# A graph layer and a quantised dense layer in one kernel: GpSimd's output rows wait for the mixing matrix, and centred rows get a buffer of their own

## The chip, the core and the metric

The kernel runs on one core of a Trainium2 chip. The core has five engines with queues of their own: TensorE (PE, matmuls and transposes, results in PSUM), VectorE (DVE), ScalarE (ACT), GpSimd (POOL, which works on SBUF only) and SyncE (SP, which here issues every DMA). They meet only through semaphores. The metric is the device time of one execution in microseconds; smaller is better.

## What is computed

The input x is 64 graphs of 128 nodes with 512 features, float32; `adj` is a 128 x 128 mask of edges. After both sublayers the input is added again:

```python
x = x + _L0_gnn_ref(_layernorm(x), adj, W_lang, W_grav, W_V, W_O, gate_logit, log_sigma)
x = x + _L0_ffn_ref(_layernorm(x), rhs)
# gnn: z_l = h W_lang^T, z_g = h W_grav^T, v = h W_V^T
A_l = maximum(zn zn^T, 0) * not_eye                  # zn: z_l, rows normalised
A_g = exp(-d2 / (2 sigma^2)) * not_eye               # d2: distances of rows of z_g
K = w_l * row_stochastic(A_l * mask) + (1 - w_l) * row_stochastic(A_g * mask)
out = (K v) W_O^T
# ffn: rows quantised to int8 range by their own largest value
acc = q_lhs @ q_rhs                                  # acc * lhs_scale * rhs_scale
```

## The kernel before

A tile is four graphs (G = 4), so there are T = 16 tiles, numbered 0 to 15. Features are four chunks of 128 (C = 4). Float32 products are made of three products of a high and a low part: ScalarE copies a PSUM result as the high part (`y_hi`, `v_hi`, `hT_hi`, `kT_hi`), VectorE subtracts it from the result for the low part (`y_lo`, ..., L679), and TensorE multiplies hi by hi, hi by lo and lo by hi (L306). A prologue combines the weights: ml and mg from W_lang and W_grav, wvo from W_V and W_O.

The work is a software pipeline. Every engine runs the function `body(i)` for i = 0 and 1 and then in a hardware loop for i = 2 to 14; the last step, i = 15, is written out. Step i does these things for three tiles at once:

- for tile i: the products y ("yl" chunks 0 to 3, then "yg" 0 to 3), v, and the half Gram matrices;
- for tile i - 1: the norms, the edges and the mixing matrix `kmat`, its transposes `kT`, K v, the first residual x1, its statistics and centred rows, quantisation q, its transposes `qT` and the four ffn products;
- for tile i + 1: layernorm (statistics, then rows h) and the transposes `hT`;
- for tile i - 2: the output rows y on GpSimd, and their store.

TensorE's order in a step is: finish the Gram matrices (L412), yl0, yl1, norms (L422, L428), yl2, yl3, yg0, yg1, the transposes of `kmat` (L437), yg2, yg3, K v for four graphs, v for four graphs, half Grams (L402), q transposes of the first half (L457), transposes of h (L354), q transposes of the second half, four ffn products (L465). Results go into a ring of six PSUM banks in this order, and a product waits until the bank's last content has been read: v of graph 0 takes the bank of yg2, v of graph 2 that of K v of graph 0.

VectorE's order is: low parts of hT, statistics of tile i + 1 (L691 to L697), norms (L801 to L809), rows 0 and 1 of h (L711), `y_lo` of yl0, language edges (L814, L818), `y_lo` of yl1, gravity edges (L824, four instructions, both inputs in SBUF), `mix` (`deg` L831 to `kmat` L842), `y_lo` of yl2, yl3, yg0, yg1, `kT_lo`, rows 2 and 3 of h (L711), `y_lo` of yg2, yg3, then `x1_rows` of two halves (L855, statistics, `ve` L697, `neg_mean` L860), `scales`, low parts of v and the rows of q, and `qT_rows` (L887).

ScalarE centres the x1 rows (`center`, L602), rounds them (`q_round`, L607), and at the end of the step scales the ffn products into y (`ffn_rows`, L613). Before the change `cen_of = y_of`: centred rows lie in the buffer y, the same in which the output rows are made. So `center` waits until the former tile's y has been stored (L600).

GpSimd makes powers of small tensors (`rstd1_rows` L1022, `inverse_norms` L1036, `rstd2_rows` L1041) and the output rows:

```python
for g in range(G):
    pool.wait_ge(ffn_out, G * t + g + 1)
    nc.gpsimd.tensor_tensor(y[:, g, :], y[:, g, :], rhs_scale[:], ALU.mult).then_inc(ffn_scaled, 1)
    pool.wait_ge(ffn_scaled, G * t + g + 1)
    nc.gpsimd.tensor_tensor(y[:, g, :], y[:, g, :], x1[:, g, :], ALU.add).then_inc(y_ready, 1)
```

These eight instructions read x1 of their tile, so `x1_rows` of the next tile waits for `y_ready`, graph by graph (L853). In GpSimd's order they stand between `inverse_norms` and `rstd2_rows`. `y_rows` first runs in step 2; those of tile 14 run in the tail.

SP stores tile i - 2 when `y_ready` says that its four rows are there (L269), and then, when the x1 rows of tile i - 1 are done, loads tile i + 2 (L273).

Of the kernel before, what the change touches and what calls it, by code (L numbers as in the profile page):

```python
# [13 lines left out]
P = 128  # L14
G = 4
# [37 lines left out]
def adj_gnn_ffn_kernel(nc, x, adj, w_lang, w_grav, w_v, w_o, gate_logit, log_sigma, ffn_rhs, out):  # L53
    B, N, D = x.shape
# [7 lines left out]
    LAST = T - 1  # L62
# [9 lines left out]
    with ExitStack() as ctx:  # L72
        def sb(name, shape, dt=F32):
            return ctx.enter_context(nc.sbuf_tensor(name, shape, dt))

        def sem(name):
            return ctx.enter_context(nc.semaphore(name))
# [29 lines left out]
        q = sb("q", [P, G, D], BF16)  # L107
        qT = sb("qT", [P, G, C, N], BF16)
        y = sb("y", [P, G, D])

        def x1_of(t):
            return h if isinstance(t, int) and t == LAST else x1

        def y_of(t, g):
            return xr[:, (LAST - 2) % XRING, g, :] if isinstance(t, int) and t == LAST else y[:, g, :]

        def q_scale_of(t):
            return q_scales[:, 1 if isinstance(t, int) and t == LAST else 0]

        cen_of = y_of  # L120
        gm = sb("gm", [P, G, N])
        e_raw = sb("e_raw", [P, G, N])
        ae = sb("ae", [P, 2 * G, N])
# [30 lines left out]
        def bank(name, k=0):  # L154
            return ring[BANK[(name, k)]]
# [28 lines left out]
        aes_ready, k_ready = sem("aes_ready"), sem("k_ready")  # L184
# [4 lines left out]
        ffn_out, ffn_scaled, y_ready, last_y_ready, stored = (sem(n) for n in ("ffn_out", "ffn_scaled", "y_ready", "last_y_ready", "stored"))  # L189
# [48 lines left out]
        def steps(eng, body):  # L238

            body(0)  # L240
            body(1)
            with eng.Fori(2, LAST) as i:
                body(i)
# [283 lines left out]
        def _(act):  # L527
# [68 lines left out]

            def center(t, half):
                act.wait_ge(neg_mean_ready, 2 * t + half + 1)
                if half == 0 and not (isinstance(t, int) and t in (0, LAST)):
                    act.wait_ge(stored, 16 * t)  # L600
                for g in (2 * half, 2 * half + 1):
                    nc.scalar.activation(cen_of(t, g), x1_of(t)[:, g, :], ACT.Identity, bias=neg_mean[:, g:g + 1]).then_inc(cen_ready, 1)  # L602

# [4 lines left out]
                                         bias=magic[:]).then_inc(qround_ready, 1)  # L608

            def ffn_rows(t, half):  # L610
                for g in (2 * half, 2 * half + 1):
                    act.wait_ge(ffn_done, G * t + g + 1)
                    nc.scalar.activation(y[:, g, :], bank("ffn", g)[:], ACT.Copy, scale=q_scale_of(t)[:, g:g + 1]).then_inc(ffn_out, 1)  # L613
# [16 lines left out]
            def body(i):  # L630
                prev = not (isinstance(i, int) and i == 0)
                t = i - 1
                y_and_k(i)
                if prev:
                    center(t, 0)
                v_out(i, 0)
                if prev:
                    center(t, 1)
                    q_round(t, 0)
                v_out(i, 1)  # L640
                if prev:
                    q_round(t, 1)
                v_out(i, 2)
                v_out(i, 3)
                half_gram_copy(i, 0)
                half_gram_copy(i, 1)
                for k in range(C):
                    act.wait_ge(hT_done, C * (i + 1) + k + 1)
                    hi_part(hT_hi[:, k, :], bank("hT", k)[:]).then_inc(hT_hi_out, 1)
                if prev:  # L650
                    ffn_rows(t, 0)
                    ffn_rows(t, 1)
# [3 lines left out]
            y_and_k(LAST)  # L656
            half_gram_copy(LAST, 0)
            center(LAST - 1, 0)
            half_gram_copy(LAST, 1)
            center(LAST - 1, 1)  # L660
# [8 lines left out]
            for half in range(2):  # L669
                center(LAST, half)  # L670
                ffn_rows(LAST - 1, half)
# [337 lines left out]
        @block.gpsimd  # L1009
        def _(pool):  # L1010
            nc.gpsimd.memset(zeros[:], 0.0).then_inc(ident_set, 1)
            pool.wait_ge(ident_set, 1)
            nc.gpsimd.affine_select(out=ident[:], in_=zeros[:], compare_op=ALU.not_equal, fill=1.0, base=0,
                                    pattern=[[-1, P]], channel_multiplier=1).then_inc(ident_set, 1)
            pool.wait_ge(ident_set, 2)
            nc.gpsimd.tensor_copy(ident_bf[:], ident[:]).then_inc(ident_set, 1)

            pool.wait_ge(const_set, 4)

            def rstd1_rows(t):  # L1020
                pool.wait_ge(ve1_ready, 2 * (t + 1))
                nc.gpsimd.tensor_tensor(rstd1[:], ve1[:], minus_half[:, 0:G], ALU.pow).then_inc(rstd1_ready, 1)  # L1022

            rstd1_rows(0)

            def y_rows(t):

                for g in range(G):
                    pool.wait_ge(ffn_out, G * t + g + 1)
                    nc.gpsimd.tensor_tensor(y[:, g, :], y[:, g, :], rhs_scale[:], ALU.mult).then_inc(ffn_scaled, 1)  # L1030
                    pool.wait_ge(ffn_scaled, G * t + g + 1)
                    nc.gpsimd.tensor_tensor(y[:, g, :], y[:, g, :], x1[:, g, :], ALU.add).then_inc(y_ready, 1)  # L1032

            def inverse_norms(t):
                pool.wait_ge(sqf_ready, t + 1)
                nc.gpsimd.tensor_tensor(rr[:, 0:G], sq_floor[:], minus_half[:, 0:G], ALU.pow).then_inc(r_ready, 1)  # L1036

            def rstd2_rows(t, half):
                s = slice(2 * half, 2 * half + 2)
                pool.wait_ge(ve2_ready, 2 * t + half + 1)  # L1040
                nc.gpsimd.tensor_tensor(rstd2[:, s], ve2[:, s], minus_half[:, s], ALU.pow).then_inc(rstd2_ready, 1)  # L1041

            def body(i):
                prev = not (isinstance(i, int) and i == 0)
                rstd1_rows(i + 1)
                if prev:
                    inverse_norms(i - 1)
                    if not (isinstance(i, int) and i == 1):
                        y_rows(i - 2)
                    rstd2_rows(i - 1, 0)  # L1050
                    rstd2_rows(i - 1, 1)
                else:
                    pool.wait_ge(rhs_steps, 1)
                    nc.gpsimd.partition_all_reduce(rhs_amax_all, rhs_amax, P, RMAX).then_inc(rhs_all, 1)

            steps(pool, body)

            inverse_norms(LAST - 1)
            y_rows(LAST - 2)
            rstd2_rows(LAST - 1, 0)  # L1060
            rstd2_rows(LAST - 1, 1)
            inverse_norms(LAST)
            rstd2_rows(LAST, 0)
            rstd2_rows(LAST, 1)
            y_rows(LAST - 1)
            for g in range(0, G, 2):
                pool.wait_ge(ffn_out, G * LAST + g + 1)
                nc.gpsimd.tensor_tensor(y_of(LAST, g), y_of(LAST, g), x1_of(LAST)[:, g, :], ALU.add).then_inc(y_ready, 1)
# [27 lines left out]
```

## Time and profile before

| | |
|---|---|
| time, median of 3 runs | 815.51 us (814.91 to 815.89) |
| span of the profiled execution | 813.4 us; the page gives no other time for it |
| TensorE matmul | 731.3 us busy (90%) |
| VectorE | 692.5 us busy (85%) |
| ScalarE | 340.1 us busy (42%) |
| GpSimd | 217.5 us busy (27%) |
| mean granted TensorE clock | 0.964 |
| chain that ended last | PE 54%, DVE 36%, issue 7% |

The span runs from the first to the last instruction; the time has some 2 us more around it. Matmuls are pipelined, and the busy time counts each from its start to the end of its results, so that a matmul of 0.40 us may be followed by the next after 0.23. TensorE and VectorE are both busy for most of the span, and the chain changes between them in each step.

### The profile page before, as it was taken

How to read it: one execution, taken by the hardware profiler on the slowest of the kernel's cores; microseconds unless marked ns; L12 is line 12 of the kernel's file. 1: busy time of each engine (PE TensorE's matmuls, PEld its weight loads, DVE VectorE, ACT ScalarE, POOL GpSimd, SP SyncE). 2: the span in 40 equal slices, each digit the busy share in tenths (PEclk: the TensorE clock that was granted, in tenths of full speed). 3: DMA queues.
4: the chain of work that ended last, by engine and by line, in shares of the span. 5: the costliest groups of instructions: out<-in, count | busy, mean ns of one | idle time of the engine just before them, and what ended most of it. 6: DMA issues, size and time to landing. Idle time of an engine off the chain costs nothing.

```text
span 813.4 us, 12386 instructions
## 1 busy us (share of the span) xinstructions
PE 731.3 (90%) x3928; PEld 596.2 (73%) x3928; DVE 692.5 (85%) x1857; ACT 340.1 (42%) x593; POOL 217.5 (27%) x194
## 2 busy tenths in 40 slices
PE   7999997979979797997979899797988979799973
PEld 6878886868768686886868678686867868687751
DVE  4899979798897979979797997979799797978897
ACT  4423442534434353443535444253444425344351
POOL 0011024060421506033050603305060230605115
PEclk9999999999999999999999999999999999999997
DMA  7210101111020110202011020111102011100102
GB/s 261 104 53 1 53 1 52 52 52 52 0 103 0 52 52 25 78 0 78 25 52 52 0 103 0 55 48 52 52 0 103 0 52 52 52 0 1 53 0 104
DMA packets 20081, 39.08 MB, mean 48 GB/s; under 512 B 992, under 2 KB 1120, under 8 KB 20064
## 3 DMA queue, kind: packets, MB, share of 16 engines
q1 hardware_dynamic: 20064, 38.87, 13.6%
q8 instruction: 9, 0.15, 0.1%
q14 instruction: 8, 0.07, 0.0%
HBM read 22.09 MB, written 16.78 MB: 48 GB/s over the span
## 4 chain that ended last, share of the span: by engine, by line
PE 54%; DVE 36%; issue 7%; ACT 1%; DVEq 1%; DMA 1%; SPq 0%; POOL 0%
PE ring L306 35%; PE gram L402 11%; DVE ae L824 7%; DVE st L691 4%; DVE hT_lo L679 3%; DVE y_lo L679 3%; DVE ae L840 2%; DVE ae L801 2%; DVE deg L831 2%; PE ring L437 2%; PE ring L333 2%; DVE coef L838 2%; DVE ae L818 1%; PE ring L354 1%; DVE kmat L842 1%
## 5 line engine op out<-in xcount | busy, mean ns | idle before, releaser
L529 ACT ACTIVATE y_hi<-ring 128x512 fp32r<-128x512 f32 x130 | 77.8, 600 | 162.3 <-PE ring L306 159.4
L306 PE MATMUL ring<-wvo_hi,hT_lo 128*128 128x512 f32 x256 | 101.9, 398 | 0.0
L306 PE MATMUL ring<-wvo_hi,hT_hi 128*128 128x512 f32 x256 | 100.9, 394 | 0.9 <-DVE y_lo L679 0.9
L306 PE MATMUL ring<-wvo_lo,hT_hi 128*128 128x512 f32 x256 | 101.1, 395 | 0.0
L1022 POOL TENSOR_TENSOR rstd<-ve,minus_half 128x4 f32<-128x4 f32 x16 | 16.2, 1012 | 313.3 <-DVE ve L697 313.3
L679 DVE TENSOR_TENSOR y_lo<-ring,y_hi 128x512 fp32r<-128x512 f32 x130 | 84.5, 682 | 7.9 <-ACT y_hi L529 7.7
L1041 POOL TENSOR_TENSOR rstd<-ve,minus_half 128x2 f32<-128x2 f32 x32 | 22.4, 701 | 222.2 <-DVE ve L697 222.2
L1032 POOL TENSOR_TENSOR y<-y,x 128x512 f32<-128x512 f32 x60 | 80.0, 1333 | 4.7
L1030 POOL TENSOR_TENSOR y<-y,rhs_scale 128x512 f32<-128x512 f32 x60 | 79.4, 1323 | 0.0
L402 PE MATMUL gram<-y_lo,hT_hi 128*128 128x256 f32 x256 | 72.3, 283 | 0.0
L402 PE MATMUL gram<-y_hi,hT_hi 128*128 128x256 f32 x256 | 72.3, 283 | 0.0
L402 PE MATMUL gram<-y_hi,hT_lo 128*128 128x256 f32 x256 | 72.3, 282 | 0.0
L306 PE MATMUL ring<-hT_hi,mg_hi 128*128 128x512 f32 x160 | 72.2, 451 | 0.0
L602 ACT ACTIVATE y<-x,neg_mean 128x512 f32<-128x512 f32 x60 | 40.1, 716 | 73.1 <-DVE neg_mean L860 73.1
L306 PE MATMUL ring<-hT_lo,mg_hi 128*128 128x512 f32 x160 | 69.4, 434 | 0.0
L306 PE MATMUL ring<-hT_hi,mg_lo 128*128 128x512 f32 x160 | 68.5, 428 | 0.0
L887 DVE TENSOR_SCALAR qT<-ring 128x1024 bf16<-128x1024 bf16 x32 | 21.8, 684 | 53.9 <-PE ring L457 53.9
L437 PE MATMUL ring<-ident,kmat 128*128 128x128 f32 x64 | 14.6, 371 | 58.3 <-DVE kmat L842 58.3
L306 PE MATMUL ring<-hT_hi,ml_hi 128*128 128x512 f32 x160 | 65.9, 412 | 0.0
L306 PE MATMUL ring<-hT_hi,ml_lo 128*128 128x512 f32 x160 | 63.4, 396 | 0.0
L306 PE MATMUL ring<-hT_lo,ml_hi 128*128 128x512 f32 x160 | 63.3, 396 | 0.0
L465 PE MATMUL ring<-q_rhs,qT 128*128 128x512 bf16 x256 | 59.2, 385 | 1.9 <-DVE h L855 1.9
(150 smaller groups left out, 1779.4 us busy)
## 6 DMA issues: line engine op xcount, KB each, us to landing
xr<-in_x_dram SPq DMA_DIRECT2D x16, 1024.0 KB, 5.3
out_dram<-y SPq DMA_DIRECT2D x15, 1024.0 KB, 4.3
xr<-in_L_gnn_W_lang_dram SPq DMA_DIRECT2D x4, 256.0 KB, 5.6
y<-in_L_gnn_W_O_dram SPq DMA_DIRECT2D x1, 1024.0 KB, 8.1
xr<-in_L_gnn_W_grav_dram SPq DMA_DIRECT2D x1, 1024.0 KB, 10.3
x<-in_L_gnn_W_V_dram SPq DMA_DIRECT2D x1, 1024.0 KB, 13.7
y<-in_L_ffn_rhs_dram SPq DMA_DIRECT2D x1, 1024.0 KB, 8.3
out_dram<-xr SPq DMA_DIRECT2D x4, 256.0 KB, 2.1
```

The costliest lines, as they stand in the source:

```text
L306: mm = nc.tensor.matmul(dst, lhs(a, k), rhs(b, k), start=(n == 0), stop=(n == last))
L402: mm = nc.tensor.matmul(gram[:, g], hT[a][:, k, g * N:(g + 1) * N], yT[b][:, k, g], start=(n == 1), stop=(n == 6 * C), skip_group_check=True)
L437: mm = nc.tensor.transpose(dst[:, g * N:(g + 1) * N], kmat[:, g, :], ident[:])
L465: mm = nc.tensor.matmul(dst[:], qT[:, g, k, :], q_rhs[:, k, :], start=(k == 0), stop=(k == C - 1))
L529: return nc.scalar.activation(dst, src, ACT.Copy)
L602: nc.scalar.activation(cen_of(t, g), x1_of(t)[:, g, :], ACT.Identity, bias=neg_mean[:, g:g + 1]).then_inc(cen_ready, 1)
L679: return nc.vector.tensor_tensor(dst, src, hi.bitcast(F32), ALU.subtract)
L691: nc.vector.bn_stats(st[:, g, :], src(g)).then_inc(st_sem, 1)
L824: nc.vector.scalar_tensor_tensor(ae[:, G + g], e_raw[:, g], 1.0, edge_mask[:], ALU.min, ALU.mult, accum_out=sums[:, G + g:G + g + 1]).then ...
L1030: nc.gpsimd.tensor_tensor(y[:, g, :], y[:, g, :], rhs_scale[:], ALU.mult).then_inc(ffn_scaled, 1)
L1032: nc.gpsimd.tensor_tensor(y[:, g, :], y[:, g, :], x1[:, g, :], ALU.add).then_inc(y_ready, 1)
L1041: nc.gpsimd.tensor_tensor(rstd2[:, s], ve2[:, s], minus_half[:, s], ALU.pow).then_inc(rstd2_ready, 1)
```

## The change

Two things are changed. Centred rows of all tiles but the last go into a new buffer `cen` of the size of y; the last tile's still lie in its own place. `center` no longer waits for the store; the wait stands now before `ffn_rows`, which is then the first to write y. And `y_rows(t)`, before its first instruction, waits until `kmat` of tile t + 1 is written, except for tile 14, whose rows are made in the tail.

```diff
@@ -107,6 +107,7 @@
         y = sb("y", [P, G, D])
+        cen = sb("cen", [P, G, D])
@@ -117,7 +118,9 @@
-        cen_of = y_of
+        def cen_of(t, g):
+            return y_of(t, g) if isinstance(t, int) and t == LAST else cen[:, g, :]
+
@@ -596,8 +599,6 @@
             def center(t, half):
                 act.wait_ge(neg_mean_ready, 2 * t + half + 1)
-                if half == 0 and not (isinstance(t, int) and t in (0, LAST)):
-                    act.wait_ge(stored, 16 * t)
@@ -608,6 +609,8 @@
             def ffn_rows(t, half):
+                if half == 0 and not (isinstance(t, int) and t == 0):
+                    act.wait_ge(stored, 16 * t)
@@ -1025,6 +1028,8 @@
             def y_rows(t):
 
+                if not (isinstance(t, int) and t == LAST - 1):
+                    pool.wait_ge(k_ready, t + 2)
                 for g in range(G):
```

In GpSimd's queue, in the loop's body, from the small powers to the first output row, before the change:

```order
L1022 TENSOR_TENSOR rstd<-ve,minus_half 128x4 [waits ve1_ready]
L1036 TENSOR_TENSOR rr<-sq_floor,minus_half 128x4 [waits sqf_ready]
L1029 ISA
L1030 TENSOR_TENSOR y<-y,rhs_scale 128x512 [waits ffn_out]
L1032 TENSOR_TENSOR y<-y,x 128x512 [waits ffn_scaled]
```

and after it (three more pairs and then the two `rstd2` instructions follow in both):

```order
L1025 TENSOR_TENSOR rstd<-ve,minus_half 128x4 [waits ve1_ready]
L1041 TENSOR_TENSOR rr<-sq_floor,minus_half 128x4 [waits sqf_ready]
L1034 ISA [waits k_ready]
L1035 TENSOR_TENSOR y<-y,rhs_scale 128x512 [waits ffn_out]
L1037 TENSOR_TENSOR y<-y,x 128x512 [waits ffn_scaled]
```

No instruction changed its place in the queue; a wait for `k_ready` stands at the head of the eight.

In ScalarE's queue, in the loop's body, where the x1 rows of the first half are centred and rounded, before:

```order
L600 REGISTER_ALU [waits neg_mean_ready]
L602 ACTIVATE y<-x,neg_mean 128x512 [waits stored]
L602 ACTIVATE y<-x,neg_mean 128x512
L577 ISA
L529 ACTIVATE v_hi<-ring 128x512 [waits v_done]
```

and after:

```order
L603 ACTIVATE cen<-x,neg_mean 128x512 [waits neg_mean_ready]
L603 ACTIVATE cen<-x,neg_mean 128x512
L580 ISA
L532 ACTIVATE v_hi<-ring 128x512 [waits v_done]
...
L613 REGISTER_ALU
L615 ISA [waits stored]
L616 ACTIVATE y<-ring,q_scales 128x512 [waits ffn_done]
```

The wait for the store has moved from the centred rows to the first ffn output, at the end of the step, and the centred rows have another destination.

## Rows read from the trace of the kernel before

**Rows 1.** Who waited for whom: us in total, times, longest.

```profile
PE ring L437 <- DVE kmat L842: 58.3, 14, 4.3
DVE qT L887 <- PE ring L457: 53.9, 15, 4.0
```

**Rows 2.** Timeline, VectorE, step 8: start, us, engine, line, operation, out<-in, count.

```profile
407.62 1.96 DVE L711 TENSOR_SCALAR h<-xr,mv,rstd 128x512 f32 x2
...
411.52 0.68 DVE L679 TENSOR_TENSOR y_lo<-ring,y_hi 128x512 fp32r<-128x512 f32 x1
412.12 1.40 DVE L824 SCALAR_TENSOR_TENSOR ae<-e_raw,edge_mask 128x128 f32<-128x128 f32 x1
...
416.37 1.11 DVE L831 TENSOR_TENSOR deg<-sums,rr 128x8 f32<-128x8 f32 x1
...
420.12 0.69 DVE L842 TENSOR_TENSOR kmat<-ae 128x512 f32<-128x512 f32 x1
```

**Rows 3.** Timeline, GpSimd, step 8: first and last of eight instructions.

```profile
407.96 1.33 POOL L1030 TENSOR_TENSOR y<-y,rhs_scale 128x512 f32<-128x512 f32 x1
...
417.53 1.27 POOL L1032 TENSOR_TENSOR y<-y,x 128x512 f32<-128x512 f32 x1
```

**Rows 4.** Timeline, VectorE, step 1, the same instructions.

```profile
77.32 1.00 DVE L711 TENSOR_SCALAR h<-xr,mv,rstd 128x512 f32<-128x512 f32 x2
...
80.54 0.28 DVE L824 SCALAR_TENSOR_TENSOR ae<-e_raw,edge_mask 128x128 f32<-128x128 f32 x1
...
81.50 0.17 DVE L831 TENSOR_TENSOR deg<-sums,rr 128x8 f32<-128x8 f32 x1
...
83.61 0.69 DVE L842 TENSOR_TENSOR kmat<-ae 128x512 f32<-128x512 f32 x1
```

**Rows 5.** Timeline, TensorE, around L437 in steps 1 and 2; brackets: idle before.

```profile
86.35 0.60 PE L437 MATMUL ring<-ident,kmat 128*128 128x128 f32 x4
...
127.91 0.39 PE L306 MATMUL ring<-hT_lo,mg_hi 128*128 128x512 f32 x1
128.14 0.40 PE L306 MATMUL ring<-hT_hi,mg_lo 128*128 128x512 f32 x1
132.82 0.63 PE L437 MATMUL ring<-ident,kmat 128*128 128x128 f32 x4 [4.28 <-DVE kmat L842]
```

**Rows 6.** Windows after L437, steps 1 and 8; granted clock third from the end.

```profile
86.00:90.00 4.00, 4.00 (x21) 3.29 (x20) 2.91 (x7) 2.28 (x4) 0.00 (x0) 1.00 0.00 0
...
420.90:424.90 4.00, 3.94 (x14) 3.36 (x15) 3.82 (x7) 1.13 (x2) 0.00 (x0) 0.63 0.45 169
```

**Rows 7.** Timeline, TensorE, around L437 in steps 14 and 15.

```profile
707.77 1.09 PE L437 MATMUL ring<-ident,kmat 128*128 128x128 f32 x4 [4.27 <-DVE kmat L842]
...
750.89 0.40 PE L306 MATMUL ring<-hT_hi,mg_lo 128*128 128x512 f32 x1
754.01 0.63 PE L437 MATMUL ring<-ident,kmat 128*128 128x128 f32 x4 [2.72 <-DVE kmat L842]
```

**Rows 8.** Timeline, VectorE, step 1, after the mixing matrix.

```profile
88.39 0.99 DVE L711 TENSOR_SCALAR h<-xr,mv,rstd 128x512 f32<-128x512 f32 x2
89.30 1.28 DVE L679 TENSOR_TENSOR y_lo<-ring,y_hi 128x512 fp32r<-128x512 f32 x2
...
93.56 1.28 DVE L855 TENSOR_TENSOR x<-ring,xr 128x512 f32<-128x512 f32 x2
...
109.24 0.69 DVE L887 TENSOR_SCALAR qT<-ring 128x1024 bf16<-128x1024 bf16 x1 [3.78 <-PE ring L457]
```

**Rows 9.** Timeline, TensorE, step 1: the first product of v, graph 0.

```profile
91.62 0.40 PE L306 MATMUL ring<-wvo_hi,hT_hi 128*128 128x512 f32 x1
```

**Rows 10.** Timeline, VectorE: last x1 rows of tile 14, and a small instruction in the tail.

```profile
762.44 1.28 DVE L855 TENSOR_TENSOR x<-ring,xr 128x512 f32<-128x512 f32 x2
...
796.53 1.19 DVE L874 TENSOR_SCALAR q_scales<-amax_s 128x2 f32<-128x2 f32 x1
```

**Rows 11.** DMA issues of the page: queue, count, KB each, median us to landing.

```profile
out_dram<-y SPq DMA_DIRECT2D x15, 1024.0 KB, 4.3
```

## The prediction, made before the changed kernel was run

> **What bounds the kernel now.** I read first which engine waits for which. In the fourteen steps 2 to 15 TensorE stands still once per step, 58.3 us in all, before the transposes of the mixing matrix (L437), until VectorE has written `kmat` (L842) [rows 1]. VectorE in its turn waits in another place of the step, 3.6 us on average, for TensorE's transposes of q (L457) [rows 1]. So neither engine bounds a step alone: the end is set by a loop that runs on VectorE in the first part of a step (statistics, norms, edges, mix) and on TensorE in the second.
>
> Next I read VectorE's timeline in step 8, from the rows of h to `kmat` [rows 2], beside GpSimd's [rows 3]. While GpSimd makes the rows of y (eight instructions from 407.96 to 418.80, 10.84 us), the first of VectorE's gravity edges (L824) takes 1.40 us and the four together, from 412.12 to `deg` at 416.37, 4.25; `deg` (L831), 8 numbers a partition, takes 1.11; the pair of h rows takes 1.96. The reader is to see that `deg` ends at 417.48, just before GpSimd goes from its seventh instruction to its eighth at 417.53, as if it had waited for the seventh; that `y_lo` at 411.52, with one operand in PSUM, takes 0.68 in the same stretch; and that `kmat`, which starts at 420.12, after GpSimd's last one, is not slow.
>
> Step 1 is the control: there `y_rows` does not run. The same instructions take 0.28 (the first edge), 0.96 (the four, 80.54 to 81.50), 0.17 (`deg`) and 1.00 (the h pair), and `kmat` itself the same 0.69 [rows 4]. `kmat` ends at 84.30, and TensorE goes on to L437 at 86.35 without idling [rows 5]: it comes 2.05 us later than its input. So step 1 shows the loop as TensorE bounds it, and that is what the change makes of steps 2 to 15 if GpSimd's rows do no harm in their new place.
>
> **What the change removes.** GpSimd's wait for `k_ready` puts all eight instructions behind `kmat`.
> VectorE up to `kmat`, per step: the pair of h rows 1.96 - 1.00 = 0.96; the four edges 4.25 - 0.96 = 3.29; `deg` 1.11 - 0.17 = 0.94. Together 5.2 us, with small ones (`coef`, `wr`) beside them. The wait of TensorE is 4.2, so it is covered, and `kmat` leads as it does in step 1.
>
> What that is worth is read on TensorE, not from those 5.2. In step 2 its last matmul before the transposes starts at 128.14; such matmuls start 0.23 apart (127.91, 128.14), so it could go on at 128.38, and goes on at 132.82 [rows 5]: 4.44 us. From L437 in step 1 (86.35) to this point is 42.03 us, and it holds a second part of a step without an idle spell ahead of it and a first part whose TensorE work is the loop's. Before, L437 comes at 132.82 in step 2 and 707.77 in step 14 [rows 5, 7]: 574.95 / 12 = 47.91 us per step. The difference is 5.88. It is more than the 4.44 by 1.44 us, and the windows show why: the granted clock is 0.63 just after the spell in step 8, between the levels 1.2 and 2.4 GHz, and 1.00 at the same place in step 1 [rows 6]. That loss goes with the spell.
>
> The sum:
> - step 2: 4.44
> - the twelve steps from there to step 14: 12 x 5.88 = 70.6
> - step 14 to 15: before 754.01 - 707.77 = 46.24. TensorE would be ready at 750.89 + 0.23 = 751.12 [rows 7], and 1.44 of what precedes is clock: 751.12 - 707.77 - 1.44 = 41.91. Gain 4.33.
> - Together 79.4 us at L437 of step 15.
>
> **What it adds or moves.** (a) *The h rows 2 and 3.* In step 1 they run from 88.39, 4 us after `kmat` [rows 8]; now GpSimd is busy there, 84.4 to 95.2. Their output is not urgent, but the low part of chunk yg2 stands behind them on VectorE (89.30 to about 89.98), and TensorE wants its bank at 91.62 [rows 8, 9]: 1.64 us of cover. The nearest row is the other h pair, which lost 0.96 beside the same GpSimd work: hidden, cost 0. If both instructions wait for a whole one of GpSimd (1.33 [rows 3]) it is 2.66, and TensorE loses 1.0 per step. I take 0, since the row is the same instruction on the same shape, and keep 1.0 for the range.
>
> The Trainium skill ("SBUF — State Buffer", "Who interferes with whom", and "VectorE: DVE Perf Modes", the tier table) says that the pair of ports that the two engines share is an exclusive lock, held for an instruction, and that single-input fp32 work from SBUF runs in a mode that uses it. The trace agrees that such rows are slowed, 1.96 for 1.00 [rows 2, 4]. Read strictly it speaks for 2.66 here and is the second case below, where the row gives 0.96 and the first.
>
> (b) *The small ones behind x1.* `ve` and `neg_mean` of the first half are of the kind that did wait once (L874 took 1.19 in the tail, beside GpSimd [rows 10]); instructions with a PSUM operand, as y_lo and x1 have, did not [rows 2]. In step 1 `ve` and `neg_mean` stand just before 93.56 [rows 8], so they can be pushed to 95.2 at most. VectorE idles 3.78 us later, before qT (109.24) [rows 8], and that hides it.
>
> (c) *A new meeting: x1_rows waits for `y_ready`.* It was met long before; now y's four rows are ready 2.7, 5.4, 8.1 and 10.9 us after `kmat`, so in step 1's times at 87.1, 89.8, 92.5 and 95.2. x1 rows want the first two from 90.58 on (89.30 + 1.28), the third at 93.56 and the fourth half of 1.28 later, at 94.2 [rows 8]. The last is 1.0 late. Behind it stand VectorE's statistics and the scales; ScalarE's centring follows them. The 3.78 us of idle before qT cover it, even with (a) or (b): the slips do not add up, as all of them end with GpSimd's last row. What is late next would be the q transposes, and TensorE reaches them no earlier than in step 1.
>
> (d) *GpSimd's queue:* `rstd2` of both halves stands behind the eight. The first can start at 95.2. `amax_s` needs it, and stands behind x1's second half (done at 94.84), two statistics and two reductions over 512 elements; at the 0.64 of an x1 row each (an estimate) that is 97.4. `rstd1` and `inverse_norms` are ahead of the new wait and not touched.
>
> (e) *SP's queue:* the store was issued 2 us before `kmat` was there and is now issued 10.9 after it, and the load behind it waits for x1 rows in any case; that load is for two tiles later. Store and next writing of y: rows end at 95.2, and 4.3 us to landing [rows 11] make it about 100. ScalarE's wait for `stored` stands now before `ffn_rows`, whose input does not exist before qT at 109.24. Cost 0, 9 us of cover. The own buffer for centred rows is what keeps that wait away from `center`, which would else stand still from 94 to 100. By itself it takes no time out: same instructions, same shapes.
>
> (f) *The tail.* After L437 of step 15, at 0: `kmat` leads by 2.05, so y's last row is ready at 10.9 - 2.05 = 8.9 and x1's last row is done at 9.6. Before, it was done at 762.44 + 1.28 - 754.01 = 9.71 [rows 7, 10]. VectorE's chain from there to the end of the program is long and unchanged. So what TensorE gains after step 15 (1.4 of clock) is lost at this row: 0, with -1.5 to +1 as bounds.
>
> **Result.** The span becomes 813.4 - 79.4 = 734.0 us. The page gives no whole time for the profiled execution, only its span; the median of the timed runs is 2.1 above the span, and I keep that: 736.1.
>
> **The rivals.**
> 1. *TensorE-bound steps, as summed.* For it: step 1 in the same trace, GpSimd's work apart. 733 to 740.
> 2. *The collision moves with the rows.* h rows 2 and 3 both wait out a whole GpSimd instruction, the bank of v0 comes late, TensorE loses up to 1.0 in each of 13 steps: 736.1 + 13 = 749. Against it: the pair that has been seen lost 0.96. 740 to 750.
> 3. *The clock does not come back.* If the 1.44 us per step are the load's and not the spell's, 13 x 1.44 = 19 stay: 755. Against it: 1.00 in step 1.
> 4. *The slow edges have another cause,* and the change does not make VectorE's stretch shorter: then `kmat` ends where it did, the cover of x1 shrinks, and the time stays at 815. Against it: step 1, and the place of each slow one in GpSimd's timeline.
> 5. *Slower: GpSimd is the loser.* Its eight instructions now stand beside a dense VectorE, and x1's last row waits for them. They may take 10.84 + (3.78 - 1.0) = 13.6 us before TensorE feels it, and 13.6 + 5.88 = 19.5 before a step is longer than now. At 21.7 (each twice as long) a step costs 2.2 more than before: 815.5 + 13 x 2.2 = 844. Against it: they take 1.3 beside busy VectorE today.
>
> **How the numbers follow.** Chances: first 0.73, second 0.13, third 0.05, fourth 0.03, fifth 0.03; 0.03 for something unseen between 755 and 815. The likeliest gives 736.1. The range goes to 748, taking in most of the second case, and down to 732, as nothing but the tail's 1.5 lies below the TensorE bound. A measurement of this kernel can tell some 0.2% from no change: faster by more than that 0.95, within it 0.02, slower 0.03.
>
> **What would show it.** In the changed profile: no wait of TensorE for `kmat` in steps 2 to 15; L437 every 42.0 us; the edges at 0.28 and `deg` at 0.17; granted clock 1.00 through the loop; VectorE's idle before qT still there, 1 to 3 us; at most a small wait of x1 for GpSimd's last row. It would be wrong if TensorE waits before v0 for yg2's low part (second case), if q's transposes wait for VectorE (the slips do add up), or if L437 comes 43.5 us apart with clock 0.96 (third).

## The result, and the profile after

The changed kernel takes 738.13 us (median; 736.85 to 740.18) where the kernel before took 815.21 in the same comparison. The ratio is 0.905, with a 95% interval of 0.904 to 0.907. The forecast was 736.1, in a range of 732 to 748. The profiled execution took 738.8 us, its span is 736.9; the forecast's span was 734.0. The change adds three lines ahead of most of the code, so L437 of before is L440 now, L824 is L827, L711 is L714, L679 is L682.

The page's busy times and its chain of work, of the changed kernel:

```profile
PE 709.1 (96%) x3913; PEld 580.8 (79%) x3928; DVE 628.8 (85%) x1857; ACT 338.6 (46%) x593; POOL 221.3 (30%) x194
...
PE 89%; DVE 7%; DMA 1%; issue 1%; SPq 0%; ACT 0%; POOL 0%; DVEq 0%
```

TensorE is now busy for 96% of the span, and 89% of the chain that ended last is its work. Who waited for whom (us in total, times, longest), the rows that answer to [rows 1]:

```profile
POOL y L1035 <- DVE kmat L845: 91.8, 14, 8.0
DVE qT L890 <- PE ring L460: 29.7, 15, 3.8
...
PE ring L309 <- DVE y_lo L682: 2.9, 7, 0.9
```

TensorE's 58.3 us of waiting for `kmat` [rows 1] are gone. GpSimd waits for it in TensorE's place, where it costs nothing. TensorE's waits for `y_lo` are now seven, 2.9 us in all: one of 0.9 at the start of the program, which stood there before, and six new ones of about 0.34.

The gravity edges over the whole run (count: minimum, median, maximum in ns, first and last start):

```profile
L827 DVE SCALAR_TENSOR_TENSOR ae<-e_raw,edge_mask x64: 278/284/290, 81.6 to 700.1; 128x128 f32<-128x128 f32 x64
```

Not one of the 64 is slow. Before, these had a maximum of 1398 ns. VectorE in one step, which answers to [rows 2]:

```profile
331.86 1.00 DVE L714 TENSOR_SCALAR h<-xr,mv,rstd 128x512 f32 x2
...
335.91 0.17 DVE L834 TENSOR_TENSOR deg<-sums,rr 128x8 f32<-128x8 f32 x1
...
338.02 0.69 DVE L845 TENSOR_TENSOR kmat<-ae 128x512 f32<-128x512 f32 x1
...
342.79 1.97 DVE L714 TENSOR_SCALAR h<-xr,mv,rstd 128x512 f32 x2
```

The first h pair is back at 1.00 and `deg` at 0.17, as in step 1 [rows 4]; the second pair, behind `kmat`, is now the slow one. GpSimd beside it, the first, third and fourth of its eight instructions (it answers to [rows 3]):

```profile
338.89 1.30 POOL L1035 TENSOR_TENSOR y<-y,rhs_scale 128x512 f32<-128x512 f32 x1 [6.45 <-DVE kmat L845]
...
341.50 1.31 POOL L1035 TENSOR_TENSOR y<-y,rhs_scale 128x512 f32<-128x512 f32 x1
342.88 1.59 POOL L1037 TENSOR_TENSOR y<-y,x 128x512 f32<-128x512 f32 x1
```

The window after L440 in that step has TensorE busy throughout and the granted clock, third from the end, at 1.00, where it was 0.63 [rows 6]:

```profile
340.00:344.00 4.00, 4.00 (x21) 3.24 (x21) 2.92 (x5) 2.19 (x4) 3.84 (x4) 1.00 0.00 0
```

**Where the time went.** L440 comes at 87.42 in step 1 and at 679.28 in step 15, 591.86 us later; before it was 86.35 to 754.01, 667.66. So the loop gave 75.80. The start cost 1.07 (in the runs below L437 of step 1 lies between 85.9 and 88.6), and the stretch behind L437 of step 15 fell from 59.39 to 57.62, a gain of 1.77. Together 76.5, which is 813.4 - 736.9.

The start's loss goes with TensorE's clock. From 20 to 24 us the granted clock is 0.59 in the changed kernel and 1.00 in the kernel before. Ahead of it, between 17 and 20 us, TensorE waited three times for VectorE's `ml_lo`, 1.37 us in all. But f2, g1 and e1 have the same three waits (1.47 in f2), keep 1.00 and start at 85.94 to 85.98, so these waits alone do not decide it.

**Steps of two lengths.** L440 in steps 3 to 7 starts at 171.46, 213.48, 256.12, 298.14 and 340.75. Eight of the fourteen steps are 42.02 long, the forecast's length; the six that begin with steps 4, 6, 8, 10, 12 and 14 are 42.61 to 42.64. In a long one TensorE shows this (brackets: idle before):

```profile
303.18 0.39 PE L309 MATMUL ring<-v_hi,kT_lo 128*128 128x512 f32 x1
303.90 0.50 PE L309 MATMUL ring<-wvo_hi,hT_hi 128*128 128x512 f32 x1 [0.34 <-DVE y_lo L682]
304.24 0.39 PE L309 MATMUL ring<-wvo_lo,hT_hi 128*128 128x512 f32 x1
```

The first product of v was due at 303.18 + 0.23 = 303.41 and starts at 303.90, and the one behind it follows after 0.34 instead of 0.23: 0.49 + 0.11 = 0.60, the whole excess. The bracket shows less than 0.49, as it counts from the end of the matmul before (303.18 + 0.39), not from where the next one was due. It is the place of the second rival. VectorE there:

```profile
300.17 3.08 DVE L714 TENSOR_SCALAR h<-xr,mv,rstd 128x512 f32 x2
303.17 1.27 DVE L682 TENSOR_TENSOR y_lo<-ring,y_hi 128x512 fp32r<-128x512 f32 x2
```

and GpSimd's third, fourth and fifth instruction:

```profile
298.88 1.29 POOL L1035 TENSOR_TENSOR y<-y,rhs_scale 128x512 f32<-128x512 f32 x1
300.24 1.29 POOL L1037 TENSOR_TENSOR y<-y,x 128x512 f32<-128x512 f32 x1
301.49 1.47 POOL L1035 TENSOR_TENSOR y<-y,rhs_scale 128x512 f32<-128x512 f32 x1
```

The h pair takes 3.08 in the long step, 1.97 in the short one. Both times it comes just as GpSimd goes from its third instruction to its fourth: at 300.17 with the third ending at 298.88 + 1.29 = 300.17, and at 342.79 with it ending at 342.81. In the short step the first h row is let in and the fourth GpSimd instruction is stretched to 1.59; in the long one it is the h row that waits for the whole fourth. In both, the second h row waits for the next one: the pairs end 0.29 after GpSimd's fifth (301.49 + 1.47 = 302.96, and 303.25) and after its fourth (342.88 + 1.59 = 344.47, and 344.76). So my reading was a race for a gap of 0.07 us between two GpSimd instructions. That was a theory until the runs f1, f2, f4 and g1.

### The profile page after: what moved, and what is told of

It reads as the page before. It is cut to its first block, busy times and chain, and to the rows that moved or that the text cites. A ratio compares the mean times of both kernels' runs of the same rounds, so it can differ in the third digit from the quotient of the medians.

```text
span 736.9 us, 12372 instructions
## 1 busy us (share of the span) xinstructions
PE 709.1 (96%) x3913; PEld 580.8 (79%) x3928; DVE 628.8 (85%) x1857; ACT 338.6 (46%) x593; POOL 221.3 (30%) x194
## 4 chain that ended last, share of the span: by engine, by line
PE 89%; DVE 7%; DMA 1%; issue 1%; SPq 0%; ACT 0%; POOL 0%; DVEq 0%
PE ring L309 58%; PE gram L405 12%; PE ring L468 7%; PE ring L357 4%; PE gram L415 2%; PE ring L460 2%; DVE y_lo L682 1%; DMA xr<-in_L_gnn_W_grav_dram 1%; PE ring L336 1%; PE ring L425 1%; PE ring L440 1%; PE gram L431 1%; DVE q L886 1%; DVE st L694 1%; DVE gm L720 1%
## 5 line engine op out<-in xcount | busy, mean ns | idle before, releaser
L682 DVE TENSOR_TENSOR y_lo<-ring,y_hi 128x512 fp32r<-128x512 f32 x130 | 84.5, 682 | 17.9 <-ACT y_hi L532 17.9
L603 ACT ACTIVATE cen<-x,neg_mean 128x512 f32<-128x512 f32 x60 | 40.1, 716 | 100.4 <-DVE neg_mean L863 100.4
L309 PE MATMUL ring<-hT_hi,mg_hi 128*128 128x512 f32 x160 | 64.6, 404 | 0.0
L309 PE MATMUL ring<-hT_hi,mg_lo 128*128 128x512 f32 x160 | 63.4, 396 | 0.0
L309 PE MATMUL ring<-hT_lo,mg_hi 128*128 128x512 f32 x160 | 63.3, 396 | 0.0
L309 PEld LDWEIGHTS ring<-wvo_hi,hT_hi 128*128 128x128 f32 x256 | 48.1, 188 | 17.0 <-DVE y_lo L682 4.6
L468 PE MATMUL ring<-q_rhs,qT 128*128 128x512 bf16 x241 | 56.0, 386 | 2.8 <-DVE h L858 2.1
L309 PEld LDWEIGHTS ring<-wvo_lo,hT_hi 128*128 128x128 f32 x256 | 48.1, 188 | 11.8
L309 PEld LDWEIGHTS ring<-wvo_hi,hT_lo 128*128 128x128 f32 x256 | 48.1, 188 | 11.2
```

Of the source, the lines that this page charges most:

```text
L309: mm = nc.tensor.matmul(dst, lhs(a, k), rhs(b, k), start=(n == 0), stop=(n == last))
L468: mm = nc.tensor.matmul(dst[:], qT[:, g, k, :], q_rhs[:, k, :], start=(k == 0), stop=(k == C - 1))
L682: return nc.vector.tensor_tensor(dst, src, hi.bitcast(F32), ALU.subtract)
```

## The experiments

All ratios are against the kernel before on the same chip (815.76, 816.12 and 815.69 us in the three groups). My theory: the rows' place beside VectorE's SBUF work set the old time, and TensorE's work bounds the new one. The rivals: the buffer brings time by itself; more rows could stay early; the slow edges have another cause; GpSimd becomes the bound.

**e1: the new wait alone, on the kernel before.**

```
             def y_rows(t):

+                if not (isinstance(t, int) and t == LAST - 1):
+                    pool.wait_ge(k_ready, t + 2)
```

> Before, with GpSimd's wait for the mixing matrix alone; centred rows still lie in y and centring still waits for the store. Theory (VectorE no longer meets GpSimd's rows before kmat; the loop is TensorE's): the store lands about 14 us after the kmat transposes start, the first centred row then comes some 2.0 to 2.6 us later than in the changed kernel, and VectorE's idle time there before qT (2.12 us, and 0.77 before v_lo) takes it: 738 to 745 us. Rival (the buffer of its own is needed for the gain, since ScalarE's queue stands still behind centring): at least 1 us per step more, 751 us or above.

Measured: 750.13 us (749.04 to 751.03), ratio 0.919 (0.918 to 0.921). The wait alone brings 65.6 of the 77.1 us, and the other 11.5 need the buffer. Both forecasts missed, the theory's by 5 us and the rival's by 1: the cover ran out in the loop, and the tail was not counted. ScalarE and the wait rows of this kernel:

```profile
314.22 1.34 ACT L602 ACTIVATE y<-x,neg_mean 128x512 f32<-128x512 f32 x2 [11.16 <-DMA out_dram<-y]
```

```profile
ACT y L602 <- DMA out_dram<-y: 150.2, 14, 12.2
DVE amax L866 <- ACT y L602: 41.6, 14, 4.1
...
PE ring L465 <- DVE qT L887: 5.0, 11, 0.5
...
DVE qT L887 <- PE ring L457: 4.4, 2, 3.8
```

`center` stands still until the store has landed, `amax` 3.0 us on average behind it, and VectorE's idle before qT (53.9 [rows 1], 29.7 in the changed kernel) is nearly gone: the cover is used up. TensorE now waits for `qT` ahead of the ffn products, 5.0 us in all, which is what the loop loses. The changed kernel has in this place:

```profile
307.56 1.34 ACT L603 ACTIVATE cen<-x,neg_mean 128x512 f32<-128x512 f32 x2 [6.07 <-DVE neg_mean L863]
```

By spans, e1's 748.2 is 11.3 over 736.9: its loop takes 597.10 for the 591.86, 5.2 more, its tail 65.12 for 57.62, 7.5 more, and its start was 1.4 earlier. More than half of the buffer's worth lies in the tail, where TensorE waits for a half Gram that ScalarE copies behind the late centred rows (0.25 in the changed kernel):

```profile
699.40 1.11 PE L412 MATMUL gram<-ident,half_gram 128*128 128x128 f32 x4 [4.71 <-ACT half_gram L583]
```

**e2: the buffer and the moved wait for the store alone** (the changed kernel without the two lines above).

> Before, with the buffer for centred rows and the moved store wait alone; GpSimd's rows at their old place. Theory: same as before within 0.2%, 814 to 816.5 us, since centring waited for neg_mean and not for the store. Rival (part of the 77 us is the freed wait of ScalarE): under 810 us.

Measured: 815.75 us, ratio 1.000 (0.999 to 1.002). Without the wait for `k_ready` ScalarE never waits for the store, neither in this kernel nor in the one before. The two parts are not additive: the buffer is worth 0 alone and 11.5 beside the wait.

**e3: the kernel before with next to no rows of y** (the `.then_inc` calls, left as they were, are not shown).

```
-  nc.gpsimd.tensor_tensor(y[:, g, :], y[:, g, :], rhs_scale[:], ALU.mult)
+  nc.gpsimd.tensor_tensor(y[:, g, 0:2], y[:, g, 0:2], rhs_scale[:, 0:2], ALU.mult)
-  nc.gpsimd.tensor_tensor(y[:, g, :], y[:, g, :], x1[:, g, :], ALU.add)
+  nc.gpsimd.tensor_tensor(y[:, g, 0:2], y[:, g, 0:2], x1[:, g, 0:2], ALU.add)
```

> Before, with every output-row instruction of GpSimd cut to 2 of 512 columns (so the scaling and the residual are left out for the other 510 columns of tiles 0 to 14); order and waits as before. Theory: the edges take 0.28, deg about 0.2, TensorE doesn't wait for kmat, every step takes 42.02 us, and the tail loses the collisions of tile 14's rows too (some 6 us): 726 to 732 us. Rival (it is the order of waits and not the occupation of GpSimd that cost the time): about 815 us.

Measured: 729.08 us (727.90 to 730.04), ratio 0.894 (0.892 to 0.896). L437 comes every 42.02 throughout (86.33 in step 1, 674.61 in step 15), and the edges take 278 to 294 ns. A window of one step, columns as in [rows 6], TensorE's busy time first:

```profile
296.00:338.00 42.00, 42.00 (x238) 34.54 (x237) 35.08 (x113) 20.34 (x35) 5.02 (x12) 1.00 0.13 50
```

TensorE has no idle time in 42 us. Since `kmat` waits for nothing of GpSimd's rows here, and the time fell anyway, the rows' presence beside the edges is the cause of the slow edges. The fourth rival falls.

**e4: only the last two rows wait for `k_ready`.**

```
-                if not (isinstance(t, int) and t == LAST - 1):
-                    pool.wait_ge(k_ready, t + 2)
                 for g in range(G):
+                    if g == 2 and not (isinstance(t, int) and t == LAST - 1):
+                        pool.wait_ge(k_ready, t + 2)
```

> The changed kernel, with graphs 0 and 1 of the output rows at their old place and the wait for kmat only before graph 2. Theory: four of eight instructions meet VectorE before kmat: h pair 0.96, wr 0.44, one edge 1.1 us longer, 2.5 in all, against kmat's lead of 2.05 over TensorE: TensorE waits about 0.4 us per step at the kmat transposes, granted clock stays 1.00, and 740 to 745 us. Rival (any of these rows ahead of kmat costs TensorE its own length): 4 instructions x 1.33 = 5.3, minus 2.05, 3.3 us a step and the clock with it, 780 us or more.

Measured: 757.71 us (756.20 to 758.36), ratio 0.929 (0.927 to 0.930); a miss, and one that teaches. The step is 43.77, which is 1.75 over the bound of 42.02. VectorE (the first edge, `kmat`, the second h pair):

```profile
300.02 1.39 DVE L827 SCALAR_TENSOR_TENSOR ae<-e_raw,edge_mask 128x128 f32<-128x128 f32 x1
...
304.20 0.69 DVE L845 TENSOR_TENSOR kmat<-ae 128x512 f32<-128x512 f32 x1
...
307.80 2.86 DVE L714 TENSOR_SCALAR h<-xr,mv,rstd 128x512 f32 x2
```

TensorE in the same step, and the window behind its first wait:

```profile
304.17 0.40 PE L309 MATMUL ring<-hT_hi,mg_lo 128*128 128x512 f32 x1
305.03 0.63 PE L440 MATMUL ring<-ident,kmat 128*128 128x128 f32 x4 [0.47 <-DVE kmat L845]
...
307.36 0.39 PE L309 MATMUL ring<-hT_hi,mg_lo 128*128 128x512 f32 x1
308.01 0.49 PE L309 MATMUL ring<-v_hi,kT_hi 128*128 128x512 f32 x1 [0.26 <-DVE kT_lo L682]
...
310.63 0.39 PE L309 MATMUL ring<-v_hi,kT_lo 128*128 128x512 f32 x1
311.32 0.50 PE L309 MATMUL ring<-wvo_hi,hT_hi 128*128 128x512 f32 x1 [0.29 <-DVE y_lo L682]
```

```profile
306.00:310.00 4.00, 3.74 (x17) 2.75 (x16) 4.00 (x6) 1.50 (x3) 3.84 (x4) 1.00 0.00 0
```

I had counted one wait, for `kmat`. But `kmat`'s lead of 2.05 is also what `kT_lo` and the low part for v's bank live on, so TensorE stands still three times, 1.02 us in all by the brackets. By the starts it is more: due 0.23 after the matmul before, the three come 0.63, 0.42 and 0.46 late (305.03, 308.01, 311.32), and the instructions behind them follow 0.04, 0.10 and 0.10 later than undisturbed ones. Together that is the 1.75. The clock stayed at 1.00 through the loop.

**f1: the changed kernel again.**

> The changed kernel once more, beside its variants. Theory (in six of 13 loop steps the h rows 2 and 3 both lose the race for a gap of GpSimd and TensorE loses 0.60 us; a step is 42.02 or 42.62 us and nothing between): the same two lengths again, 0 to 13 of the long one, 734 to 742 us. Rival (the 0.6 is a fixed cost of every second step): exactly six again.

Measured: 738.05 us (736.75 to 739.91), ratio 0.904 (0.902 to 0.906). Five steps are long, not six, and in other places (they begin with steps 3, 5, 6, 9 and 13). A long one and the short one after it, VectorE, then GpSimd's third and fourth instruction of each:

```profile
174.70 3.11 DVE L714 TENSOR_SCALAR h<-xr,mv,rstd 128x512 f32 x2
...
217.34 1.96 DVE L714 TENSOR_SCALAR h<-xr,mv,rstd 128x512 f32 x2
```

```profile
173.42 1.29 POOL L1035 TENSOR_TENSOR y<-y,rhs_scale 128x512 f32<-128x512 f32 x1
174.79 1.29 POOL L1037 TENSOR_TENSOR y<-y,x 128x512 f32<-128x512 f32 x1
...
216.06 1.30 POOL L1035 TENSOR_TENSOR y<-y,rhs_scale 128x512 f32<-128x512 f32 x1
217.44 1.58 POOL L1037 TENSOR_TENSOR y<-y,x 128x512 f32<-128x512 f32 x1
```

The same program gives the same two outcomes in another pattern, with the h pair 0.01 us ahead of the third instruction's end in the one and 0.02 in the other. No fixed place in the program picks the long steps. The records are too coarse to order every meeting: the pair at 344.63 is 0.01 ahead too, and takes 1.96. In e1, where the pairs come 0.01 to 0.04 ahead, one of thirteen was blocked.

**f2: the second h pair behind the low part that TensorE waits for.**

```
                     kT_lo_part(t)
-                    ln1_rows(i + 1, (2, 3))
                     ...             # y_lo of yg2 and yg3
+                    ln1_rows(i + 1, (2, 3))
```

> The changed kernel, with rows 2 and 3 of h made behind the low parts of yg2 and yg3 and not ahead of them on VectorE. Theory: TensorE gets the bank of v0 early, all loop steps take 42.02 us, 3.6 us less than the changed kernel's profiled run: 733 to 736.5 us; VectorE's idle time before qT stays 1 to 3 us. Rival (VectorE's lateness only shows at another place, x1's last row or the q transposes): not faster than the changed kernel.

Measured: 734.27 us (733.69 to 734.92), ratio 0.900 (0.898 to 0.902), 3.8 less than f1 beside it; in the profiled executions the loops make 3.1 of the difference (588.28 for 591.37). It is the best version of the study with the reference's work in it. VectorE's h pair, its idle before qT, and the window of a step:

```profile
342.04 2.42 DVE L714 TENSOR_SCALAR h<-xr,mv,rstd 128x512 f32 x2
...
360.94 0.69 DVE L890 TENSOR_SCALAR qT<-ring 128x1024 bf16<-128x1024 bf16 x1 [1.43 <-PE ring L460]
```

```profile
296.00:338.00 42.00, 42.00 (x237) 34.55 (x236) 36.69 (x112) 20.23 (x35) 14.05 (x13) 1.00 0.15 50
```

The pair still loses 1.4, with nothing urgent behind it. All steps are 42.02, from 85.94 to 674.22: 588.28 us, exactly e3's 674.61 - 86.33. With the rows' whole work done, the loop stands at TensorE's bound.

**f3: GpSimd's rows half as long again** (a third instruction in each row, which adds zero; twelve instead of eight; its semaphore is not shown).

```
+   if not (isinstance(t, int) and t == LAST - 1):
+       nc.gpsimd.tensor_tensor(graphs(y[:, g, :]), graphs(y[:, g, :]), per_graph(zeros[:]), ALU.add)
```

> The changed kernel, with an addition of zero as a third GpSimd instruction per output row in tiles 0 to 13, so 12 instructions in place of 8, some 16.2 us in place of 10.8. Theory (x1's last row waits for y, and 2.9 us of idle time in VectorE's second part hide the first of it): the last row of y comes 14.3 us after the kmat transposes, 4.2 later than x1 wants it, TensorE loses 1.3 to 2.7 us per step, 755 to 773 us. Rival (GpSimd's length doesn't matter once it is behind kmat): within 3 us of the changed kernel.

Measured: 774.40 us (772.28 to 774.96), ratio 0.948 (0.946 to 0.951). It is 1.4 above the forecast's 773. The rows end 16.3 or 16.6 after `kmat`, and the steps are 44.3 or, most of them, 44.57. VectorE waits for the last row:

```profile
322.99 0.69 DVE L859 TENSOR_TENSOR x<-ring,xr 128x512 f32<-128x512 f32 x1 [3.31 <-POOL y L1041]
```

and TensorE behind it:

```profile
287.43 0.61 PE L461 MATMUL ring<-ident_bf,q 128*128 128x128 bf16 x8 [1.06 <-DVE q L887]
...
290.07 0.62 PE L461 MATMUL ring<-ident_bf,q 128*128 128x128 bf16 x8 [0.28 <-DVE v_lo L683]
```

The fifth rival's mechanism exists, and its threshold lies near where the prediction put it: the steps are 2.3 and 2.55 over 42.02, which is what the rows last beyond 14.0 us, for a forecast of 13.6. The changed kernel, with 10.9 to 11.2, is under it. The loss per step was within the expected 1.3 to 2.7; what had not been counted is the tail, 63.14 behind L437 of step 15, 5.0 more than f1's 58.11.

**f4: all four h rows ahead of the edges** (`ln1_rows(i + 1, (0, 1, 2, 3))` there in every step that has edges, none behind `kmat`).

> The changed kernel, with all four h rows made at the place of rows 0 and 1, before the edges. Theory: kmat comes 0.95 us later, its lead over TensorE of 2.05 falls to 1.1 and still hides it; no h row meets GpSimd; steps of 42.02 us, 733 to 737 us. Rival (the lead is not free, as the four y_lo behind the mix need it): TensorE waits at kT_lo or before v0 as in the run with two rows early, and the time is 740 us or more.

Measured: 736.24 us (735.97 to 736.89), ratio 0.903 (0.900 to 0.904). VectorE:

```profile
330.83 1.91 DVE L714 TENSOR_SCALAR h<-xr,mv,rstd 128x512 f32 x4
```

Four rows take 1.91, undisturbed, and all steps are 42.02 (87.61 to 675.89). A collision is left all the same: `neg_mean`, 128x2, takes 1.26 for 0.16 in the middle of GpSimd's rows (304.69), and costs the step nothing. Its loop and tail are f2's within 0.2 us. Its profiled start lies 1.67 later, with a granted clock of 0.62 from 20 to 24 us where f2 has 1.00, and that makes the 1.5 by which its span is over f2's. All five executions of f4 are longer than all five of f2, so whether the edit has a part in this start is open.

**g1: the rows released 1.9 us later,** by `y_lo` of chunk yg0 in place of `kmat`.

```
-                    pool.wait_ge(k_ready, t + 2)
+                    pool.wait_ge(y_lo_out, 2 * C * (t + 2) + C + 1)
```

> The changed kernel, with GpSimd's rows released not by kmat but by the low part of yg0, three VectorE instructions or 1.9 us later in the step. Theory (the two step lengths come from a race: rows 2 and 3 of h are issued 4.09 us after kmat, within some 0.03 us of the end of GpSimd's third instruction, and lose or win the gap): with the starts moved by 1.9 us h arrives in the middle of an instruction, so the outcome is the same in every step, one length of step throughout, no mixture; the pair waits for about 0.6 and 1.3 us, 2.9 us in all, so steps of 42.4 to 42.7 us, 740 to 747 us. Rival (no race, the two lengths alternate for a reason of their own, as a loop's code or the loads): the mixture stays.

Measured: 736.03 us (735.03 to 736.53), ratio 0.903 (0.901 to 0.904). The mixture of two lengths is gone, as the race theory said; but all steps are 42.02 (85.95 to 674.23) and not 42.4 to 42.7, so the size was a miss. VectorE:

```profile
298.08 2.29 DVE L714 TENSOR_SCALAR h<-xr,mv,rstd 128x512 f32 x2
...
306.92 0.69 DVE L858 TENSOR_TENSOR x<-ring,xr 128x512 f32<-128x512 f32 x1 [0.84 <-POOL y L1037]
```

The pair now comes in the middle of GpSimd's second instruction (297.35 to 298.65): it waits 0.57 for the rest of it and then for one whole one. The loss is 1.3, inside the cover of 1.64. The price is at the other end: x1's last row waits 0.84, in the tail 1.95, and the tail is 58.97 for f2's 57.78.

## Why the prediction was right, and where it was off

**The bound (right).** TensorE-bound steps of 42.02 with GpSimd's work apart were read from step 1. The sum was 79.4 us at L437 of step 15, and the changed kernel got 75.8 of it. In f2, where nothing but TensorE's work is left on the path, it is 667.66 - 588.28 = 79.4. e3 gives the same 588.28 by another road. The 1.44 of clock came back with the spells, as the granted 1.00 through the whole loop shows, and the third rival falls. That the time came out within 2.0 us of the forecast is in part luck: the loop gave 3.6 us less than summed and the start cost 1.1, but the tail gave 1.8 where 0 was taken, and 2.9 is left on the span.

**(a) The second h pair (wrong).** I took cost 0, from the row of the other pair, and TensorE lost 0.60 in six of fourteen steps: 3.6 us, all of what the loop fell short of the sum (79.4 - 75.8 = 3.6). The step that failed is "I take 0, since the row is the same instruction on the same shape". The shape was the same, but not the moment: at 407.62 the pair started 0.34 ahead of GpSimd's first instruction at 407.96 [rows 2, 3], so its first row met nothing and only its second waited. Behind `kmat` GpSimd is already at work. The pair can then lose 3.08 - 1.00 = 2.08; against the cover of 1.64 that is 0.44, beside the 0.49 by which TensorE was late. So the second rival's mechanism was right, its loss of 2.66 too large by the share of an instruction, and it decides only in some of the steps. The rule that holds in the runs here: where the first row of a pair is blocked, it waits for what is left of the running GpSimd instruction, and the second row for the whole next one. Such pairs took 2.29, 2.42, 2.86 and 3.08, with 0.57 (g1), 0.70 (f2), 1.15 (e4) and 1.36 (the long step, to 300.24 + 1.29) left: each is 1.71 to 1.72 and what is left. A pair that comes first takes 1.96 to 1.98.

The Trainium skill ("SBUF — State Buffer", "Who interferes with whom") says that whichever of the two engines issues first holds the shared pair of ports for its whole instruction and the other stands fully blocked. The trace agrees in both directions: 3.08 where GpSimd was first, and GpSimd's own instruction stretched from 1.29 to 1.59 where the h row was.

**(b) and (c) (right).** `ve` of the first half is blocked in the changed kernel itself, 1.15 for 0.17 at 264.15 and so in each of the seven steps in which the h pair came first; g1 has it too (1.03), and it costs no step anything. The small wait of x1 for GpSimd's last row, forecast at 1.0, does not come in the loop, since the blocked instructions make VectorE itself later there; only the tail has it, 0.72. VectorE's idle before qT is still 1.78 to 2.12 in steps 2 to 14, inside the 1 to 3 forecast, and f3 puts the threshold at 14.0 for the forecast 13.6:

```profile
321.62 0.69 DVE L890 TENSOR_SCALAR qT<-ring 128x1024 bf16<-128x1024 bf16 x1 [2.12 <-PE ring L460]
```

**(d) (right, untested alone).** No wait of ScalarE or VectorE for the late `rstd2` shows in the step.

**(e) The store and the buffer (right in kind).** The wait for the store before `ffn_rows` costs nothing: those rows follow at 324.68, and the store, issued at 307.21, lands 5.2 us later in the median. The sentence that the buffer keeps the wait away from `center` is what e1 shows, and "by itself it takes no time out" is what e2 shows. What the prediction left unpriced is what the wait would cost without the buffer: 11.3 us by the spans, 7.5 of them in the tail, where a late `center` holds up the half Gram that TensorE waits for.

**(f) The tail (mis-sized).** I took 0, from -1.5 to +1, and it gained 1.77. VectorE, the changed kernel (x1's last row of tile 14), then the kernel before, further back in the tail:

```profile
687.89 0.69 DVE L858 TENSOR_TENSOR x<-ring,xr 128x512 f32<-128x512 f32 x1 [0.72 <-POOL y L1037]
```

```profile
771.62 0.69 DVE L679 TENSOR_TENSOR v_lo<-ring,v_hi 128x512 fp32r<-128x512 f32 x1 [1.28 <-ACT v_hi L529]
```

The row itself came as forecast, only a little sooner: done at 9.30 after L440, 9.6 foreseen, 9.71 before. But VectorE did not pace that stretch alone, as I had put it: before, it idled 1.28 further on for ScalarE. What TensorE gained was therefore not all lost again at x1's row: VectorE starts that low part 16.00 after L440 now and 17.61 before, and of the 1.77, 1.59 is there by the last L440 (24.46 after that of step 15, before 26.05). That this one idle spell gave it is argued from the rows, not tried.

**What stays open.** The start moves a span by up to 2.7 us. In the changed kernel, f4 and e4 it goes with a clock of 0.59 to 0.67 from 20 to 24 us; f1 has 0.59 from 12 to 16 us, behind a wait of 2.22 us for weights. Why the clock falls there in some executions and not in others is not shown. That f4 would equal f2 with the same start was only argued.

## What to carry to other kernels

Where GpSimd and VectorE blocked each other here, the price was the rest of the running instruction and, for a pair of rows, a whole one more, so place the long GpSimd rows where VectorE's neighbours have no urgent follower, and put what TensorE waits for ahead of the blocked instruction: f2 did it with one line moved. When a wait is moved on a queue, follow the buffer to its next user, since the wait was worth 65.6 us alone and 11.5 more only when the centred rows no longer sat behind the store. And before a row of the trace is taken as the price of the same instruction elsewhere, look whether the other engine was already running at its start.

## What the runs showed that I had not expected

- The outcome of such a meeting can hang on hundredths of a microsecond and change from step to step: h pairs of 1.97 and 3.08 alternate in one execution with a repeating pattern and in the next without one.
- A TensorE wait costs more than its bracket shows: 0.34 of idle is 0.60 of step, and 1.02 in three waits is 1.75. The starts of the matmuls give the whole of it.
- The price is the other engine's instruction and not the size of one's own: `ve` and `neg_mean`, 128x2, went from 0.17 and 0.16 to 1.15 and 1.26.
- In the loop, waits of 0.26 to 0.47 us leave the granted clock at 1.00 (e4), while the spell of 4.3 before had 0.63 behind it [rows 6]. But at the start three waits of 0.44 to 0.54 us had 0.59, 0.62 or 0.67 behind them in three executions and 1.00 in three others. What decides between them was not tried.
- Not every VectorE instruction meets GpSimd. In the changed kernel the two `x` rows beside it, with an operand in PSUM, take 1.27, and its statistics 1.29; both are no slower than in step 1 ([rows 8] for `x`) or in e3.
